# Two layers of attention and gated FFN on eight cores: three additions and two products of the FP4 quantizer on GpSimd, and alternating score buffers with a split maximum in the attention

## The chip, the cores and the metric

The kernel runs on the 8 cores of one Trainium2 chip, each with its own sequence of the batch; no core waits for another. The metric is the device time in microseconds of the slowest core. The profile is one execution, seen on the slowest core (core 3).

## The reference

Each core gets x of one sequence, 2048 by 1024, and all weights. Cut to what is computed:

```python
for attn, ffn in ((L0_attn, L0_ffn), (L1_attn, L1_ffn)):
    xn = layernorm(x)
    x = x + attn(xn) * silu(ffn(xn))
# L0_attn: causal softmax attention, 16 heads of 64
# L0_ffn:  fp4_linear(silu(fp4_linear(xn, w_gate)) * fp4_linear(xn, w_up), w_down), 2816 hidden
# fp4_linear quantizes both its operands in blocks of 16:
scale = max(abs(block)) / 6
q = GRID[searchsorted(MID, abs(x / scale))] * sign(x) * scale   # 8 grid values, 7 midpoints
# L1_attn: linear attention with a Taylor feature map, and a sliding window of 64
# L1_ffn:  gated FFN with int8 weights, 3072 hidden
```

## The kernel before

One program per core runs four phases one behind the other, with a barrier between them: `phase_l0f` (layer-0 FFN), `phase_l0a` (layer-0 attention), `phase_l1f` and `phase_l1a`.

Every operation goes through the emitter `Em`. It writes each engine's instructions in program order, and ahead of each the waits for the results that it reads and for the readers and writers of what it overwrites, found by comparing intervals of the tensors. A wait stands in its engine's queue, and all that follows on that engine is behind it. Two properties of the intervals matter here. An interval is the offset plus the span over all dimensions, the partition step among them:

```python
lo = int(ap.offset)
span = 0
for step, cnt in list(ap.ap):
    span += abs(int(step)) * (int(cnt) - 1)
hi = lo + span + 1
```

So two column ranges of one SBUF tensor overlap by it, though they share no byte, such as the two halves of a double buffer in one tensor. And a PSUM tensor always counts as a whole.

`phase_l0f` quantizes weights first: 22 tiles each of gate and up (128 by 1024) and 24 tiles of down (8 rows of 1024, 1024 and 768 columns), then 16 tiles of x behind a LayerNorm. `emit_quant` cuts each tile into slices of 512 columns (the last of a 768 tile is 256) and calls `_quant_slice` for each, with the halves of its buffers in turn. The slice: block maxima (L242), scale and its inverse (L245 to L252), the scaled values z (L253), all on VectorE; Abs and Sign on ScalarE (L257, L259); then seven comparisons against the midpoints, each with its step of the grid (`cmp`, L263), summed up by six additions (`add`, L269), with the two buffers b0 and b1 used again and again; at last the product with the scale (L285) and the one with the sign (L290). From the comparisons on, everything is on VectorE. The tile is then transposed by TensorE and evicted by ScalarE (`emit_tp8`, L298 and L305).

The FFN itself goes over 16 token tiles and 6 groups of hidden columns (five of 512, one of 256). For each group TensorE makes gate and up (L404 to L409), ScalarE and VectorE make the hidden row (L410 to L415), which is quantized as one slice, transposed, evicted and multiplied by the down weights (L421). The program order is also TensorE's: gate and up of the next group stand behind the transposes and the down products of this one.

`phase_l0a` goes over 4 groups of 4 query tiles and, for each query tile `qt`, over 16 heads. A head has a `front` (scores, maxima, exponentials) and a `tail` (normalization, transposes, product with V, output at L707); `Pipe` emits the front of head h ahead of the tail of head h-1. For `qt` of 8 and above (128 heads) the front splits the keys: A, the first 1024, in `ps_s0`, and B, the rest with the diagonal block, in `ps_s1`, for every head. The maximum of A is one reduction (L585), from which the bias of the exponential of A comes (L588, L591). The small columns m_A, md, mb and others lie in one tensor, `mrow`. The output of a head is written over its queries (`a_col` is `q_col`), and since columns of one tensor overlap by the intervals, the scores of head h+1 also wait for L707 of head h-1.

Of the kernel before, what the change touches and what calls it, by code (L numbers as in the profile page):

```python
# [11 lines left out]
ALU = mybir.AluOpType  # L12
# [217 lines left out]
def _quant_slice(em, src, dst, W, q, par):  # L230
# [37 lines left out]
    def add(dstb, a, bb, eng="dve"):  # L268
        em.op(eng, lambda e: e.tensor_tensor(out=dstb, in0=a, in1=bb, op=ALU.add),  # L269
              ins=[a, bb], outs=[dstb])  # L270
# [3 lines left out]
    add(b2, b0, b1)  # L274
    cmp(b0, 2)
    cmp(b1, 3)
    add(b3, b0, b1)
    cmp(b0, 4)
    cmp(b1, 5)
    add(b2, b2, b3)  # L280
    add(b3, b0, b1)
    cmp(b0, 6)
    add(b1, b3, b0)
    add(b0, b2, b1)
    em.op("dve", lambda e: e.tensor_tensor(  # L285
# [4 lines left out]
    em.op("dve", lambda e: e.tensor_tensor(out=dst, in0=b1, in1=b4, op=ALU.mult),  # L290
# [144 lines left out]
def phase_l0a(nc, em, es, dd, C):  # L435
# [49 lines left out]
    for t4 in range(4):  # L485
# [39 lines left out]
        for qq in range(4):  # L525
            qt = t4 * 4 + qq
            kpre = qt * 128
            for h in range(H):
                def mk(h=h, qt=qt, qq=qq, kpre=kpre):
# [9 lines left out]
                    sA = (ps_s0, ps_s1)[par] if qt < 8 else ps_s0  # L539
# [6 lines left out]
                    def front():  # L546
# [37 lines left out]
                        else:  # L584
                            em.op("dve", lambda e: e.tensor_reduce(  # L585
                                out=m_A, in_=sA[:, 0:1024], axis=AX.X, op=ALU.max),
                                ins=[sA[:]], outs=[m_A])
                            em.op("dve", lambda e: e.tensor_scalar(  # L588
                                out=mb, in0=m_A, scalar1=-scale, scalar2=None,
                                op0=ALU.mult), ins=[m_A], outs=[mb])  # L590
                            em.op("act", lambda e: e.activation(  # L591
                                out=Pb[:, pb0:pb0 + 1024], in_=ps_s0[:], func=AF.Exp,
                                scale=scale, bias=mb, accum_out=z_A),
                                ins=[ps_s0[:], mb],
                                outs=[Pb[:, pb0:pb0 + 1024], z_A])
                            for lo in range(0, b_len, 512):
                                w = min(512, b_len - lo)
                                emit_mm(em, ps_s1[:, lo:lo + w],
                                        [(q_h, k_h(1024 + lo, w))],
                                        tag=f"qkB{qt}.{h}")  # L600
                            emit_mm(em, ps_s1[:, b_len:b_len + 128],
                                    [(q_h, k_h(kpre, 128))], tag=f"qkdB{qt}.{h}")
                            em.op("dve", lambda e: e.tensor_tensor(
                                out=sdmh, in0=ps_s1[:, b_len:b_len + 128],
                                in1=mdiag, op=ALU.add),
                                ins=[ps_s1[:], mdiag], outs=[sdmh])
# [3 lines left out]
                            if b_len:  # L610
                                em.op("dve", lambda e: e.tensor_reduce(
                                    out=m_f, in_=ps_s1[:, 0:b_len], axis=AX.X,
                                    op=ALU.max), ins=[ps_s1[:]], outs=[m_f])
# [12 lines left out]
                            if b_len:  # L626
                                em.op("act", lambda e: e.activation(
                                    out=Pb[:, pb0 + 1024:pb0 + 1024 + b_len],
                                    in_=ps_s1[:, 0:b_len], func=AF.Exp,
                                    scale=scale, bias=mb, accum_out=z_d),  # L630
                                    ins=[ps_s1[:], mb],
# [818 lines left out]
```

How the kernel before makes its waits and increments, by code:

```python
            def body(e):  # L140
                for it in self.items[stream]:
                    if it[0] == "w":
                        e.wait_ge(sems[it[1]], it[2])
                    else:
                        _, fn, dom, inc, tag = it
                        instr = fn(e)
                        instr.then_inc(sems[dom], inc)
```

## Time and profile before

| what | value |
|---|---|
| median of the two runs shown | 11604.0 us (11545.19 and 11662.81) |
| the profiled execution | 11579.59 us |
| its span, first to last instruction | 11578.0 us, the slowest of 8 cores (11507.1 to 11578.0) |
| TensorE busy | 4044.2 us, 35% of the span |
| VectorE busy | 4479.6 us, 39% |
| ScalarE busy | 2170.7 us, 19% |
| GpSimd busy | 335.4 us, 3%, 416 instructions, nearly all in the last phase |
| chain that ended last | VectorE 36%, TensorE 30%, ScalarE 13%, no wait shown 13% |

Shares are taken over four phases with different limits. The phases lie one behind the other: weights and x are quantized until about 1930 us, the layer-0 FFN runs until about 3862, the layer-0 attention until about 7600, then follow the FFN and the attention of layer 1.

### The profile page before, as it was taken

The page shows a single profiled execution, that of the slowest core. Times are in us where ns is not written, and L with a number is a line of the kernel's source. Part 1 is how long each engine was busy: PE and PEld are TensorE (multiplying, and loading weights), DVE is VectorE, ACT ScalarE, POOL GpSimd, SP SyncE. Part 2 cuts the span into 40 slices and gives each one's busy share as a digit, 9 for nine tenths or more (in the row PEclk, how much of TensorE's full clock was granted, in tenths as well). Part 3 has the DMA queues.
Part 4 walks back from the last instruction along what each step waited for, and adds up shares of the span by engine and source line. Part 5 has one row for each costly group of instructions (what it writes and reads, how often), then busy time and mean ns, then how long its engine had stood idle before and what let it go on. Part 6 is the DMA issues. An engine that isn't in the chain of part 4 may idle for free.

```text
span 11578.0 us, 84907 instructions; the slowest of 8 cores (11507.1 to 11578.0 us)
## 1 busy us (share of the span) xinstructions
PE 4044.2 (35%) x19680; PEld 1960.4 (17%) x19680; DVE 4479.6 (39%) x11136; ACT 2170.7 (19%) x4482; POOL 335.4 (3%) x416
## 2 busy tenths in 40 slices
PE   0000001333333323234223333329734454444444
PEld 0000000111111101111111111216511111211111
DVE  7777766444444223223223333321123333233332
ACT  1111111111111221221222222211221111111111
POOL 0000000000000000000000000000001101011011
PEclk9999999666666656555555555558955555655655
DMA  0000000000000200000000000030110000000000
GB/s 27 24 24 24 23 18 11 6 4 4 6 4 6 75 0 29 0 0 29 0 0 22 8 1 1 1 113 16 52 49 1 25 5 1 29 1 1 29 1 19
DMA packets 54655, 199.27 MB, mean 17 GB/s; under 512 B 5888, under 2 KB 6176, under 8 KB 54176
## 3 DMA queue, kind: packets, MB, share of 16 engines
q1 hardware_dynamic: 54176, 193.85, 5.0%
q8 instruction: 183, 3.00, 0.1%
q14 instruction: 296, 2.42, 0.1%
HBM read 160.27 MB, written 33.55 MB: 17 GB/s over the span
## 4 chain that ended last, share of the span: by engine, by line
DVE 36%; PE 30%; ACT 13%; issue 13%; DMA 3%; DVEq 2%; POOL 2%; ACTq 0%; SPq 0%; POOLq 0%
DVE l0f_qb L263 6%; DVE l0f_qb L269 6%; PE l1a_psm L314 4%; PE l0a_pspr L314 4%; PE l0f_psab L314 3%; PE l0f_psdn L314 3%; ACT l0a_pt L305 3%; PE l0a_pss L314 2%; PE l0a_pstp L298 2%; PE l1a_pso L314 2%; DVEq L143 2%; PE l1f_psg L314 2%; PE l1f_psu L314 2%; PE l1f_psdn L314 2%; DVE l0f_qb L285 2%
## 5 line engine op out<-in xcount | busy, mean ns | idle before, releaser
L298 PE MATMUL l0f_pstp<-cstb_sb,l0f_scrb 128*128 128x128 bf16 x1008 | 136.0, 303 | 2955.8 <-DVE l0f_scrb L290 2955.8
L298 PE MATMUL l0a_pstp<-cstb_sb,l0a_p 128*128 128x128 bf16 x2176 | 272.7, 307 | 1697.5 <-DVE l0a_p L685 1130.8
L263 DVE TENSOR_SCALAR l0f_qb<-l0f_qy 128x512 bf16<-128x512 f32 (+1 forms) x1848 | 694.7, 412 | 301.2 <-ACT l0f_qy L257 215.6
L269 DVE TENSOR_TENSOR l0f_qb<-l0f_qb 128x512 bf16<-128x512 bf16 (+1 forms) x1584 | 652.8, 412 | 140.0 <-DVE l0f_qb L263 3.0
L298 PEld LDWEIGHTS l0f_pstp<-cstb_sb,l0f_scrb 128*128 128x128 bf16 x1008 | 93.2, 133 | 3018.1 <-issue 3018.1
L298 PEld LDWEIGHTS l0a_pstp<-cstb_sb,l0a_p 128*128 128x128 bf16 x2176 | 213.1, 138 | 1744.6 <-issue 1744.6
L585 DVE TENSOR_REDUCE l0a_mrow<-l0a_pss 128x1 f32<-128x1024 f32 x128 | 156.8, 1225 | 831.1 <-PE l0a_pss L314 829.9
L305 ACT ACTIVATE l0a_pt<-l0a_pstp 128x1024 bf16<-128x1024 bf16 (+7 forms) x384 | 298.0, 776 | 727.2 <-PE l0a_pstp L298 707.5
L257 ACT ACTIVATE l0f_qy<-l0f_qz 128x512 f32<-128x512 f32 (+1 forms) x264 | 161.5, 612 | 1348.2 <-DVE l0f_qz L253 1348.2
L314 PE MATMUL l0a_pss<-l0a_kfm,l0a_qcol 64*128 64x512 bf16 (+3 forms) x832 | 339.0, 439 | 207.7 <-ACT l0a_qcol L707 130.3
L314 PE MATMUL l0a_pspr<-l0a_pt,l0a_vtm 128*64 128x128 bf16 x2176 | 278.1, 311 | 321.3 <-ACT l0a_pt L305 321.3
L413 DVE TENSOR_TENSOR l0f_scrf<-l0f_scrf,l0f_psab 128x512 f32<-128x512 f32 x96 | 61.7, 643 | 847.0 <-PE l0f_psab L314 847.0
L314 PE MATMUL l0f_psdn<-l0f_wdq,l0f_scrb 128*128 128x512 bf16 x704 | 313.5, 622 | 87.8 <-ACT l0f_scrb L305 87.8
L314 PEld LDWEIGHTS l0a_pspr<-l0a_pt,l0a_vtm 128*64 128x64 bf16 x2176 | 224.9, 168 | 380.9 <-issue 380.9
L1158 PE MATMUL l1a_pstp<-cstb_sb,l1a_pw 128*128 128x128 bf16 x512 | 74.9, 300 | 580.9 <-POOL l1a_pw L1150 580.9
L794 DVE TENSOR_TENSOR l1f_h3fm<-l1f_sg,l1f_psu 128x256 bf16<-128x256 f32 x192 | 80.9, 421 | 454.3 <-PE l1f_psu L314 447.9
L554 DVE TENSOR_TENSOR l0a_sdm<-l0a_pss,cstf_sb 128x128 f32<-128x128 f32 x128 | 37.3, 292 | 503.0 <-PE l0a_pss L314 498.0
L314 PE MATMUL l0f_psab<-l0f_wgq,l0f_xqfm 128*128 128x512 bf16 (+1 forms) x768 | 225.9, 450 | 1.3 <-ACT l0f_xqfm L305 1.3
L591 ACT ACTIVATE l0a_p<-l0a_pss,l0a_mrow 128x1024 bf16<-128x1024 f32 x128 | 142.9, 1116 | 403.3 <-DVE l0a_mrow L588 399.8
L314 PE MATMUL l1f_psg<-l1f_xnfm,l1f_wg 128*128 128x256 bf16 x1536 | 216.2, 288 | 1.4 <-ACT l1f_xnfm L305 1.4
L1145 DVE TENSOR_REDUCE l1a_mrow<-l1a_pw 128x2 f32<-128x512 bf16 x128 | 87.8, 686 | 331.5 <-ACT l1a_pw L1141 331.5
L314 PE MATMUL l1f_psu<-l1f_xnfm,l1f_wu 128*128 128x256 bf16 x1536 | 215.8, 288 | 0.0
(246 smaller groups left out, 8447.1 us busy)
## 6 DMA issues: line engine op xcount, KB each, us to landing
l0a_xw<-x SPq DMA_DIRECT2D x32, 512.0 KB, 4.9
l1a_xw<-x SPq DMA_DIRECT2D x32, 512.0 KB, 4.7
l0f_scrf<-wg SPq DMA_DIRECT2D x22, 512.0 KB, 4.1
l0f_scrf<-wu SPq DMA_DIRECT2D x22, 512.0 KB, 4.0
l0f_scrf<-wd SPq DMA_DIRECT2D x16, 512.0 KB, 3.8
l0f_scrf<-x SPq DMA_DIRECT2D x16, 512.0 KB, 3.7
g<-l0f_scrf SPq DMA_DIRECT2D x16, 512.0 KB, 2.6
l0a_gw<-g SPq DMA_DIRECT2D x16, 512.0 KB, 4.5
```

Of the source, the lines that this page charges most:

```text
L143: e.wait_ge(sems[it[1]], it[2])
L257: em.op("act", lambda e: e.activation(out=y, in_=z, func=AF.Abs), ins=[z], outs=[y])
L263: em.op(eng, lambda e: e.tensor_scalar(out=dstb, in0=y, scalar1=MID[j], scalar2=WJ[j], op0=ALU.is_gt, op1=ALU.mult), ins=[y], outs=[dstb])
L269: em.op(eng, lambda e: e.tensor_tensor(out=dstb, in0=a, in1=bb, op=ALU.add), ins=[a, bb], outs=[dstb])
L285: em.op("dve", lambda e: e.tensor_tensor(out=b1.rearrange("p (f b) -> p f b", b=16), in0=b0.rearrange("p (f b) -> p f b", b=16), in1=scale ...
L298: last = e.transpose(ps_tp[:, j * 128:(j + 1) * 128], in_=src_bf[:, j * 128:(j + 1) * 128], identity=ident)
L305: if evac != "act" else e.activation(out=dst3, in_=src3, func=AF.Copy),
L314: last = e.matmul(ps_ap, lhsT=l, rhs=r, start=(start and i == 0), stop=(stop and i == n - 1))
L585: em.op("dve", lambda e: e.tensor_reduce(out=m_A, in_=sA[:, 0:1024], axis=AX.X, op=ALU.max), ins=[sA[:]], outs=[m_A])
L591: em.op("act", lambda e: e.activation(out=Pb[:, pb0:pb0 + 1024], in_=ps_s0[:], func=AF.Exp, scale=scale, bias=mb, accum_out=z_A), ins=[ps_ ...
L794: em.op("dve", lambda e, pu=pu, hc=hc: e.tensor_tensor(out=h3fm[:, hc * 256:(hc + 1) * 256], in0=sg[:], in1=pu[:, 0:256], op=ALU.mult), in ...
L1145: em.op("dve", lambda e, Pwp=Pwp, zw2=zw2: e.tensor_reduce(out=zw2, in_=Pwp.rearrange("p (h w) -> p h w", w=256), axis=AX.X, op=ALU.add), ...
```

## The change

It has two parts, in two functions.

In `_quant_slice` five of the operations go to GpSimd: the three additions that sum a pair b0 + b1, the product with the scale and the product with the sign. The other three additions stay on VectorE. The buffers and the order of the operations stay as they are.

In `phase_l0a`, for `qt` of 8 and above, A lies in the score buffer of the head's parity and B in the other (`sA`, `sB`). The maximum of A is taken by two reductions of 512 columns, the second into `md`; the bias is made from both by one operation, and a new one puts the larger of the two into m_A. The diff, without the lines in which `ps_s1` only becomes `sB`:

```diff
@@ _quant_slice
     cmp(b0, 0)
     cmp(b1, 1)
-    add(b2, b0, b1)
+    add(b2, b0, b1, "pool")
     cmp(b0, 2)
     cmp(b1, 3)
-    add(b3, b0, b1)
+    add(b3, b0, b1, "pool")
     cmp(b0, 4)
     cmp(b1, 5)
-    add(b2, b2, b3)
-    add(b3, b0, b1)
+    add(b2, b2, b3, "dve")
+    add(b3, b0, b1, "pool")
     cmp(b0, 6)
-    add(b1, b3, b0)
-    add(b0, b2, b1)
-    em.op("dve", lambda e: e.tensor_tensor(
+    add(b1, b3, b0, "dve")
+    add(b0, b2, b1, "dve")
+    em.op("pool", lambda e: e.tensor_tensor(
         out=b1.rearrange("p (f b) -> p f b", b=16),
         in0=b0.rearrange("p (f b) -> p f b", b=16),
         in1=scaleb.broadcast_to([P, nb, 16]), op=ALU.mult),
         ins=[b0, scaleb], outs=[b1])
-    em.op("dve", lambda e: e.tensor_tensor(out=dst, in0=b1, in1=b4, op=ALU.mult),
+    em.op("pool", lambda e: e.tensor_tensor(out=dst, in0=b1, in1=b4, op=ALU.mult),
           ins=[b1, b4], outs=[dst])
@@ phase_l0a
-                    sA = (ps_s0, ps_s1)[par] if qt < 8 else ps_s0
+                    sA = (ps_s0, ps_s1)[par]
+                    sB = (ps_s1, ps_s0)[par]
...
                             em.op("dve", lambda e: e.tensor_reduce(
-                                out=m_A, in_=sA[:, 0:1024], axis=AX.X, op=ALU.max),
+                                out=m_A, in_=sA[:, 0:512], axis=AX.X, op=ALU.max),
                                 ins=[sA[:]], outs=[m_A])
+                            em.op("dve", lambda e: e.tensor_reduce(
+                                out=md, in_=sA[:, 512:1024], axis=AX.X, op=ALU.max),
+                                ins=[sA[:]], outs=[md])
                             em.op("dve", lambda e: e.tensor_scalar(
-                                out=mb, in0=m_A, scalar1=-scale, scalar2=None,
-                                op0=ALU.mult), ins=[m_A], outs=[mb])
+                                out=mb, in0=m_A, scalar1=md, scalar2=-scale,
+                                op0=ALU.max, op1=ALU.mult),
+                                ins=[m_A, md], outs=[mb])
+                            em.op("dve", lambda e: e.tensor_tensor(
+                                out=m_A, in0=m_A, in1=md, op=ALU.max),
+                                ins=[m_A, md], outs=[m_A])
                             em.op("act", lambda e: e.activation(
-                                out=Pb[:, pb0:pb0 + 1024], in_=ps_s0[:], func=AF.Exp,
+                                out=Pb[:, pb0:pb0 + 1024], in_=sA[:], func=AF.Exp,
                                 scale=scale, bias=mb, accum_out=z_A),
-                                ins=[ps_s0[:], mb],
+                                ins=[sA[:], mb],
                                 outs=[Pb[:, pb0:pb0 + 1024], z_A])
...
```

## Rows read from the trace of the kernel before

**Rows 1.** Busy time by stretch: us, PE, PEld, DVE, ACT, POOL busy, PEclk.

```profile
0.00:1475.00 1475.00, 67.06 (x528) 50.91 (x528) 1139.54 (x2872) 224.90 (x346) 0.20 (x4) 1.00 0.08 24
...
1917.00:3862.00 1945.00, 734.97 (x2600) 292.01 (x2600) 858.78 (x2157) 234.83 (x421) 0.00 (x0) 0.66 0.01 4
...
5350.00:7553.00 2203.00, 694.24 (x4044) 403.85 (x4042) 674.59 (x2092) 592.44 (x1265) 1.57 (x16) 0.52 0.01 4
```

**Rows 2.** Groups by line, whole span: busy us, mean ns, idle before and releaser.

```profile
L314 PE MATMUL l0a_pss<-l0a_kfm,l0a_qcol 64*128 64x512 bf16 (+3 forms) x832 | 339.0, 439 | 207.7 <-ACT l0a_qcol L707 130.3 <-ACT l0a_p L591 8.4 <-DVE l0a_mrow L633 2.1
...
L285 DVE TENSOR_TENSOR l0f_qb<-l0f_qb,l0f_qsc 128x512 bf16<-128x512 bf16 (+1 forms) x264 | 176.4, 668 | 28.2 <-DVE l0f_qb L269 0.9
...
L1150 POOL TENSOR_TENSOR l1a_pw<-l1a_pw,l1a_mrow 128x512 bf16<-128x512 bf16 x128 | 133.0, 1039 | 315.8 <-DVE l1a_mrow L1148 315.8
...
L1071 POOL CAST l1a_kv1b<-l1a_kv 128x260 bf16<-128x260 f32 x64 | 25.6, 400 | 2245.2 <-DVE l1a_kv L1067 2207.2 <-PE l1a_pso L314 38.0
```

**Rows 3.** Timeline of a weight tile: start us, us, engine, line, idle before.

```profile
306.22 0.76 DVE L263 TENSOR_SCALAR l0f_qb<-l0f_qy 128x512 bf16<-128x512 f32 x2 [0.83 <-ACT l0f_qy L257]
307.09 0.43 DVE L269 TENSOR_TENSOR l0f_qb<-l0f_qb 128x512 bf16<-128x512 bf16 x1
307.62 0.76 DVE L263 TENSOR_SCALAR l0f_qb<-l0f_qy 128x512 bf16<-128x512 f32 x2
...
311.28 0.95 DVE L269 TENSOR_TENSOR l0f_qb<-l0f_qb 128x512 bf16<-128x512 bf16 x2
312.34 0.69 DVE L285 TENSOR_TENSOR l0f_qb<-l0f_qb,l0f_qsc 128x512 bf16<-128x512 bf16 x1
313.13 0.42 DVE L290 TENSOR_TENSOR l0f_scrb<-l0f_qb 128x512 bf16<-128x512 bf16 x1
...
314.26 0.18 DVE L245 TENSOR_SCALAR l0f_qsc<-l0f_qam 128x32 f32<-128x32 f32 x1
...
314.92 1.02 ACT L305 ACTIVATE l0f_wgq<-l0f_pstp 128x1024 bf16<-128x1024 bf16 x1 [8.29 <-PE l0f_pstp L298]
...
316.28 0.63 ACT L257 ACTIVATE l0f_qy<-l0f_qz 128x512 f32<-128x512 f32 x1 [0.33 <-DVE l0f_qz L253]
```

**Rows 4.** Timeline of the layer-1 attention, around a GpSimd product.

```profile
9445.79 0.17 DVE L1148 RECIPROCAL l1a_mrow<-l1a_mrow 128x2 f32<-128x2 f32 x1
9446.10 1.04 POOL L1150 TENSOR_TENSOR l1a_pw<-l1a_pw,l1a_mrow 128x512 bf16<-128x512 bf16 x1 [2.06 <-DVE l1a_mrow L1148]
9447.24 0.69 DVE L1132 TENSOR_REDUCE l1a_mrow<-l1a_swin 128x2 f32<-128x512 f32 x1 [1.28 <-POOL l1a_pw L1150]
...
9447.28 0.59 PE L1158 MATMUL l1a_pstp<-cstb_sb,l1a_pw 128*128 128x128 bf16 x4 [5.66 <-POOL l1a_pw L1150]
```

**Rows 5.** Timeline of the FFN, the transposes behind a quantized slice.

```profile
2440.72 0.58 PE L298 MATMUL l0f_pstp<-cstb_sb,l0f_scrb 128*128 128x128 bf16 x4 [12.00 <-DVE l0f_scrb L290]
```

**Rows 6.** Timeline of the quantization of x, start of a LayerNorm on VectorE.

```profile
1913.82 1.22 DVE L190 TENSOR_REDUCE l0f_stats<-l0f_scrf 128x1 f32<-128x1024 f32 x1 [3.60 <-ACT l0f_scrf L187]
```

**Rows 7.** Timeline of the layer-0 attention, query tiles above 7, one head.

```profile
6510.90 1.22 DVE L585 TENSOR_REDUCE l0a_mrow<-l0a_pss 128x1 f32<-128x1024 f32 x1 [6.78 <-PE l0a_pss L314]
...
6512.23 0.15 DVE L588 TENSOR_SCALAR l0a_mrow<-l0a_mrow 128x1 f32<-128x1 f32 x1
...
6512.54 1.12 ACT L591 ACTIVATE l0a_p<-l0a_pss,l0a_mrow 128x1024 bf16<-128x1024 f32 x1 [3.19 <-DVE l0a_mrow L588]
...
6514.66 0.69 DVE L611 TENSOR_REDUCE l0a_mrow<-l0a_pss 128x1 f32<-128x512 f32 x1
...
6515.72 0.16 DVE L620 TENSOR_TENSOR l0a_mrow<-l0a_mrow 128x1 f32<-128x1 f32 x1
...
6519.64 0.21 DVE L677 TENSOR_SCALAR l0a_mrow<-l0a_mrow 128x1 f32<-128x1 f32 x1
```

**Rows 8.** Chain that ended last, in the FFN: start us, us, what.

```profile
2442.26 3.57 PE l0f_psdn L314 x8
2445.83 4.23 PE l0f_psab L314 x16
```

More of the change, by code:

```diff
@@ L597, in front @@
                                 w = min(512, b_len - lo)
-                                emit_mm(em, ps_s1[:, lo:lo + w],
+                                emit_mm(em, sB[:, lo:lo + w],
                                         [(q_h, k_h(1024 + lo, w))],
                                         tag=f"qkB{qt}.{h}")
-                            emit_mm(em, ps_s1[:, b_len:b_len + 128],
+                            emit_mm(em, sB[:, b_len:b_len + 128],
                                     [(q_h, k_h(kpre, 128))], tag=f"qkdB{qt}.{h}")
                             em.op("dve", lambda e: e.tensor_tensor(
-                                out=sdmh, in0=ps_s1[:, b_len:b_len + 128],
+                                out=sdmh, in0=sB[:, b_len:b_len + 128],
                                 in1=mdiag, op=ALU.add),
-                                ins=[ps_s1[:], mdiag], outs=[sdmh])
+                                ins=[sB[:], mdiag], outs=[sdmh])
                             em.op("dve", lambda e: e.tensor_reduce(
@@ L611, in front @@
                                 em.op("dve", lambda e: e.tensor_reduce(
-                                    out=m_f, in_=ps_s1[:, 0:b_len], axis=AX.X,
-                                    op=ALU.max), ins=[ps_s1[:]], outs=[m_f])
+                                    out=m_f, in_=sB[:, 0:b_len], axis=AX.X,
+                                    op=ALU.max), ins=[sB[:]], outs=[m_f])
                                 em.op("dve", lambda e: e.tensor_tensor(
@@ L628, in front @@
                                     out=Pb[:, pb0 + 1024:pb0 + 1024 + b_len],
-                                    in_=ps_s1[:, 0:b_len], func=AF.Exp,
+                                    in_=sB[:, 0:b_len], func=AF.Exp,
                                     scale=scale, bias=mb, accum_out=z_d),
-                                    ins=[ps_s1[:], mb],
+                                    ins=[sB[:], mb],
                                     outs=[Pb[:, pb0 + 1024:pb0 + 1024 + b_len], z_d])
```

## The prediction

> **What bounds the kernel now.** I read the stretches by stage first [rows 1]. The first stretch quantizes weights: VectorE is busy 1139.5 of 1475 us, TensorE 67 and GpSimd nothing. In the third (the layer-0 FFN) no engine is full: VectorE has 859 of 1945 us, TensorE 735. The same holds for the second half of the layer-0 attention, where VectorE has 675 of 2203. So the question in those two is what waits for what, and the reader should next look at the order of the instructions.
>
> In a weight tile VectorE goes from one operation to the next with some 0.1 us between them, and its only real stall is 0.83 us on ScalarE's Abs [rows 3]; the stage is VectorE's own chain. In the FFN the whole step is one chain: TensorE had been idle for 12.00 us when the transposes of the quantized slice started, and it was VectorE's last operation that released it [rows 5]. The gate products of the next step stand behind those transposes in TensorE's queue, so whatever lengthens a slice there lengthens the kernel. In the attention it is the same: before the reduction at L585 VectorE sat idle for 6.78 us until TensorE had made the scores [rows 7], and these wait in turn for the output of the head two before (L707, below), so one head follows the other serially.
>
> **The five operations that move to GpSimd.** 264 slices are quantized [rows 2]; by the loops 136 of weights, 32 of x, 96 of the FFN's hidden rows. 24 of them are 256 wide, 240 are 512 wide. In each, three of the six additions and the two final products leave VectorE.
>
> *Price of one.* No GpSimd addition of this shape is in the trace. The nearest are the 128x512 products at L1150, 1039 ns, two inputs, bf16 [rows 2]. A bound from below is the one-input conversion at L1071, 400 ns for 260 elements. I take 1.04, the same operation class and size. The handovers are shown by the same pair: VectorE's L1148 ends at 9445.96 and GpSimd starts at 9446.10 (0.14); GpSimd ends at 9447.14 and VectorE starts at 9447.24 (0.10), TensorE at 9447.28 (0.14) [rows 4]. GpSimd after its own result isn't shown; I take 0.10, as for VectorE after GpSimd, with 0.24 as the upper end.
>
> The Trainium skill (GPSIMD Engine Reference, section 3.1) gives 4497 ns for such an addition over 2048 fp32 elements against VectorE's 2293, and advises against elementwise work there. A quarter of it is an estimate of 1.12 us each, 0.08 more than the row; by it the sum below would be some 90 us higher.
>
> *The three additions are not hidden.* Each reads b0 and b1, and the comparison that comes next on VectorE overwrites b0. So VectorE waits, and all its later work is queued behind that wait. The third also waits for VectorE's addition just ahead of it, since it overwrites b3. In the trace the second comparison ends at 306.98 and the third starts at 307.62: 0.64 with VectorE's addition between [rows 3]. After: 0.14 + 1.04 + 0.10 = 1.28. Each costs 0.64, a slice 1.92, whatever the stage: 240 x 1.92 = +461 us.
>
> *The two products* could run beside the next slice. But the emitter's intervals count the partition step, so the two halves of each double buffer look overlapping to it: the write of scaleb at L245 of the next slice waits for GpSimd's read of it in the first product. What comes of that depends on what follows:
>
> Within a tile (84 times): VectorE's last addition ends at 312.23 and the next L245 starts at 314.26, 2.03 later, with both products and the reduction at L242 between. After: the reduction still runs, but L245 starts 0.14 + 1.04 + 0.10 = 1.28 after that addition: -0.75. 84 x -0.75 = -63.
>
> From one weight tile to the next (60 wide): the transposes and ScalarE's eviction (L305) stand ahead of the next Abs in ScalarE's queue. Now the eviction ends at 315.94 and Abs starts at 316.28 after 0.33 idle [rows 3]. The end of the second product moves from 1.32 after the last addition (313.55) to 0.14 + 1.04 + 0.10 + 1.04 = 2.32, so the eviction comes 1.00 later and Abs 1.00 - 0.33 = 0.67 later than now: the gain turns into a wait on ScalarE. 60 x 0.67 = +40.
>
> Behind an x tile (16): LayerNorm's reduction already waits 3.60 us for ScalarE's square, which is queued behind that eviction [rows 6]. All of the 1.00 counts: +16.
>
> In the FFN (80 wide) VectorE has nothing to do meanwhile, and the transposes wait for the second product [rows 5]. It ends 1.00 later here too: +80.
>
> The 24 narrow slices are taken at half of these (an estimate): 24 x 0.96 + 16 x 0.50 = +31. Layer-0 FFN with its quantization: 461 - 63 + 40 + 16 + 80 + 31 = +565 us.
>
> **The attention, query tiles 8 to 15 (128 heads).** The exchange of the two score buffers by parity I cost at nothing. The A scores of the next head stand in TensorE's queue behind the last head's transposes and products, and their idle time is put down to L707 (130.3 us) and only 8.4 to an exponential that still reads a score buffer [rows 2]. So 8.4 is the most that it can gain; if the new buffer were not free in time, the wait would be for L627, which ScalarE runs before the L305 and L707 that TensorE waits for anyway.
>
> The split reduction costs. Now L585 starts at 6510.90, lasts 1.22, L588 takes 0.15, and the exponential starts at 6512.54 [rows 7]. The two halves both wait for the whole buffer, so neither starts earlier. After: 0.69 + 0.10 + 0.69 instead of 1.22 (a half as L611's 512 columns, the gap as between dependent VectorE operations, 307.52 to 307.62 [rows 3]) is 0.26 more; the scaled maximum has two operands (0.21 as L677 instead of 0.15), 0.06; the maximum that repairs m_A takes 0.16, as L620, and its gap 0.10, and the exponential waits for it too, since columns of mrow look overlapping to the emitter. That is 0.58 a head, on the chain: 128 x 0.58 = +74 us. Bounds: 0.32 if the exponential need not wait for the repair (41 us), 0.68 with another gap (87 us).
>
> **Sum.** 565 + 74 = +639 on the profiled execution's 11579.6 us: 12,219, say 12,220. That execution lies 0.2% below the median of the two runs shown (11604.0), between them.
>
> **Rivals.**
>
> *A, the forecast:* each addition is a round trip that VectorE waits out. Chance 0.62, by itself 12,130 to 12,310.
>
> *B, GpSimd's work beside VectorE's slows both.* Nothing in the trace runs such a pair at once. In A the second product runs beside L245 to L249 of the next slice. Lower bound zero, upper bound a whole product: 84 x 1.04 = 87 us, as between weight tiles ScalarE's wait covers it and in the FFN VectorE is idle. 12,240 to 12,310, or with a dearer broadcast product (VectorE's own takes 0.26 more than an addition, 0.69 against 0.43 [rows 3]; 240 x 0.26 = 62) 12,370. Chance 0.25. The Trainium skill (SBUF — State Buffer, section "Who interferes with whom") says that a VectorE instruction in a two-port mode or with two inputs from SBUF and a GpSimd instruction that reads SBUF exclude each other for the whole instruction. By it this rival would hold; no row of before shows it either way.
>
> *C, TensorE's clock in the FFN stays low.* The granted clock is 0.66 there and 0.52 in the attention [rows 1], and the change makes TensorE idle longer. For it: less activity. Against: it rises inside each burst (eight products in 3.57 us, 446 ns each, then sixteen in 4.23, 264 each [rows 8]) after 12 idle us already, and the burst is unchanged. If it stayed low: 16 x 0.18 x 80 = 230 us more, 12,450. Chance 0.07.
>
> *D, the other side: not slower.* If a GpSimd operation costs what the one-input conversion does (0.40), an addition is back after 0.64, as now; L245 comes 84 x (2.03 - 0.64) = 117 us earlier in all, the second product ends 0.28 earlier than now, 96 x 0.28 = 27, and Abs between weight tiles follows it and loses its 0.33 of idle time, 60 x 0.61 = 37. These 181 less the 74 of the attention give 11,470. Per 0.1 us of the price the sum moves by 720 / 10 for the additions, 8 for L245 and 31 for the second product, 111 us: it crosses 2% at about 0.67 and zero at about 0.47. The two-input row says 1039 in the mean of 128, so D has 0.06.
>
> **From the cases to the numbers.** The likeliest is A, 12,220. Low end: a price of 0.95 takes 100 off, 12,100. High end: B's 12,370 with handovers of 0.24 behind GpSimd's own result (156 x 0.14 = 22), 12,400. That leaves out C above (0.07), D below (0.06) and some 0.07 for prices beyond these ends: two in ten. A measurement of this kernel can tell about 2% from no change. A, B and C are over 2% (232 us) slower: 0.94; D lies mostly within: 0.05 same, 0.01 faster.
>
> **What would show it.** Right: GpSimd has 1320 more instructions, L269's additions among them at about 1.04 us; VectorE idles some 1.28 us before the comparisons behind each; Abs of a tile's first slice idles no more between weight tiles, ScalarE going straight from L305 to it; the weight and x stretch grows by some 308 us, the FFN by some 257, the attention's second half by 74 (heads 0.58 longer), everything else by nothing. Wrong: a GpSimd time far from 1.04 (the sum moves by 110 us per 0.1), the additions' waits shorter than the operation itself, L245 not waiting for GpSimd, or FFN products that lose the higher clock.

## The result, and the profile after

The change makes the kernel slower: 12335.76 us in the median of 11 runs (12306.68 to 12495.48) against 11602.14 us of before (10 runs, 11516.98 to 11662.81). The ratio is 1.065, 95% interval 1.0612 to 1.0692, taken from the fast runs alone (the longest of the 11, 12495.48, has the cores of one die at a lower clock and isn't among them). The profiled execution took 12320.55 us, its span 12319.0 us.

Where it went is read best from marks that both traces have: the first gate product of the FFN, the last Silu over the down products (L428), and the first and last reduction of the A scores in the attention (L585, now L586). In us:

| stretch | before | after | difference | forecast |
|---|---|---|---|---|
| start to first gate product (weights, x) | 1942.8 | 2343.8 | +401.0 | +308 |
| from there to the last L428 (FFN) | 1919.5 | 2227.4 | +307.9 | +257 |
| to the first A reduction | 1496.0 | 1479.6 | -16.4 | 0 |
| first to last A reduction (128 heads) | 2173.6 | 2259.6 | +86.0 | +74 |
| the rest | 4046.2 | 4008.6 | -37.6 | 0 |
| span | 11578.0 | 12319.0 | +741.0 | +639 |

The third and fifth stretches run the same instructions in both kernels; in the experiments below, where they are also untouched, they lie between -31 and +67 us off those of before. So experiments are compared by the stretches that they touch, not by the span alone.

First the busy time by stretch, of after (us, then PE, PEld, DVE, ACT and POOL busy, granted clock, DMA share, GB/s), to hold against [rows 1]:

```profile
0.00:1790.00 1790.00, 67.17 (x528) 51.08 (x528) 860.54 (x2190) 216.16 (x345) 749.50 (x684) 1.00 0.06 20
2344.00:4571.00 2227.00, 715.30 (x2592) 288.10 (x2590) 623.59 (x1632) 231.07 (x416) 504.25 (x480) 0.63 0.01 4
6050.00:8331.00 2281.00, 682.41 (x4009) 399.05 (x4009) 719.49 (x2345) 590.11 (x1264) 1.57 (x16) 0.52 0.01 4
```

In the first line VectorE is busy for 48% of a stretch that grew by a fifth, where it was 77%: work left it, and it waits instead. The second shows the same in the FFN. The third shows the attention with some 45 us more of VectorE work, and the same clock as before.

One term of the FFN's difference is in no sum of the forecast: how long TensorE's own instructions take. The same 2592 instructions of TensorE were busy for 734 us of that stretch in before and for 715 on the core above. On core 1 of the same execution it was 677, and the FFN took 2190 us instead of 2227; five others were like it. The same view of core 1:

```profile
2344.00:4535.00 2191.00, 676.86 (x2592) 278.94 (x2592) 623.49 (x1632) 231.93 (x418) 504.22 (x480) 0.65 0.01 4
```

The stretch less TensorE's busy time is steadier: 1184 to 1185 us in before and 1511 to 1514 in after, on the six cores whose records are complete. So all but TensorE's time grew by 326 us in the FFN, and the 308 are what is left after the 18 us by which TensorE was shorter on the profiled core.

The groups by line of after, whole span (busy us, mean ns of one | idle before and what ended it), say what VectorE waits for:

```profile
L269 POOL TENSOR_TENSOR l0f_qb<-l0f_qb 128x512 bf16<-128x512 bf16 (+1 forms) x792 | 874.4, 1104 | 2640.3 <-DVE l0f_qb L263 2276.5 <-DVE l0f_qb L269 363.8
L263 DVE TENSOR_SCALAR l0f_qb<-l0f_qy 128x512 bf16<-128x512 f32 (+1 forms) x1848 | 695.1, 412 | 1372.9 <-POOL l0f_qb L269 1092.7 <-ACT l0f_qy L257 278.8 <-ACT l0f_qb L259 1.0
...
L290 POOL TENSOR_TENSOR l0f_scrb<-l0f_qb 128x512 bf16<-128x512 bf16 (+1 forms) x264 | 292.0, 1106 | 38.7 <-POOL l0f_qb L285 1.3
L285 POOL TENSOR_TENSOR l0f_qb<-l0f_qb,l0f_qsc 128x512 bf16<-128x512 bf16 (+1 forms) x264 | 267.8, 1015 | 453.9 <-DVE l0f_qb L269 453.9
```

VectorE's comparisons wait 1092.7 us for GpSimd's additions, more than the 874.4 us that these run: no part of one is hidden. The timeline of a weight tile, of after (start us, us, engine, line, idle before), shows one such trip after the other, and then the products; it answers [rows 3]:

```profile
320.06 0.76 DVE L263 TENSOR_SCALAR l0f_qb<-l0f_qy 128x512 bf16<-128x512 f32 x2 [1.40 <-POOL l0f_qb L269]
320.97 1.15 POOL L269 TENSOR_TENSOR l0f_qb<-l0f_qb 128x512 bf16<-128x512 bf16 x1 [1.01 <-DVE l0f_qb L263]
322.22 0.76 DVE L263 TENSOR_SCALAR l0f_qb<-l0f_qy 128x512 bf16<-128x512 f32 x2 [1.40 <-POOL l0f_qb L269]
322.90 0.42 DVE L269 TENSOR_TENSOR l0f_qb<-l0f_qb 128x512 bf16<-128x512 bf16 x1
323.52 1.15 POOL L269 TENSOR_TENSOR l0f_qb<-l0f_qb 128x512 bf16<-128x512 bf16 x1 [1.41 <-DVE l0f_qb L269]
...
325.66 0.95 DVE L269 TENSOR_TENSOR l0f_qb<-l0f_qb 128x512 bf16<-128x512 bf16 x2
326.53 0.68 DVE L242 TENSOR_REDUCE l0f_qam<-l0f_scrf 128x32 f32<-128x512 f32 x1
326.75 1.05 POOL L285 TENSOR_TENSOR l0f_qb<-l0f_qb,l0f_qsc 128x512 bf16<-128x512 bf16 x1 [2.08 <-DVE l0f_qb L269]
327.91 0.18 DVE L245 TENSOR_SCALAR l0f_qsc<-l0f_qam 128x32 f32<-128x32 f32 x1 [0.71 <-POOL l0f_qb L285]
327.95 1.15 POOL L290 TENSOR_TENSOR l0f_scrb<-l0f_qb 128x512 bf16<-128x512 bf16 x1
328.20 0.35 DVE L248 RECIPROCAL l0f_qr<-l0f_qsc 128x32 f32<-128x32 f32 x1
328.66 0.48 DVE L249 TENSOR_SCALAR l0f_qr<-l0f_qr 128x32 f32<-128x32 f32 x1
...
330.36 1.02 ACT L305 ACTIVATE l0f_wgq<-l0f_pstp 128x1024 bf16<-128x1024 bf16 x1 [12.04 <-PE l0f_pstp L298]
331.28 0.62 ACT L257 ACTIVATE l0f_qy<-l0f_qz 128x512 f32<-128x512 f32 x1
```

The first comparisons end at 320.82, GpSimd starts 0.15 later, takes 1.15, and VectorE is back at 322.22: 1.40 idle. The last two lines show what the forecast said of the weight tiles: ScalarE goes from L305 straight to the next Abs, which had 0.33 of idle time in between before. One line was in no forecast: L249, 128x32, took 0.18 before and takes 0.48 here.

In the FFN, the timeline of after shows TensorE's transposes waiting for both products; before they waited 12.00 us [rows 5]:

```profile
2813.80 1.05 POOL L285 TENSOR_TENSOR l0f_qb<-l0f_qb,l0f_qsc 128x512 bf16<-128x512 bf16 x1 [1.74 <-DVE l0f_qb L269]
2814.99 1.15 POOL L290 TENSOR_TENSOR l0f_scrb<-l0f_qb 128x512 bf16<-128x512 bf16 x1
...
2816.29 0.58 PE L298 MATMUL l0f_pstp<-cstb_sb,l0f_scrb 128*128 128x128 bf16 x4 [15.51 <-POOL l0f_scrb L290]
```

And one head of the attention, timeline of after, to hold against [rows 7]:

```profile
7004.90 0.58 PE L314 MATMUL l0a_pss<-l0a_kfm,l0a_qcol 64*128 64x512 bf16 x1 [0.62 <-ACT l0a_qcol L715]
...
7006.32 0.69 DVE L586 TENSOR_REDUCE l0a_mrow<-l0a_pss 128x1 f32<-128x512 f32 x1 [6.68 <-PE l0a_pss L314]
...
7007.12 0.69 DVE L589 TENSOR_REDUCE l0a_mrow<-l0a_pss 128x1 f32<-128x512 f32 x1
7007.92 0.21 DVE L592 TENSOR_SCALAR l0a_mrow<-l0a_mrow 128x1 f32<-128x1 f32 x1
7008.23 0.16 DVE L596 TENSOR_TENSOR l0a_mrow<-l0a_mrow 128x1 f32<-128x1 f32 x1
...
7008.54 1.11 ACT L599 ACTIVATE l0a_p<-l0a_pss,l0a_mrow 128x1024 bf16<-128x1024 f32 x1 [3.90 <-DVE l0a_mrow L596]
```

From the first reduction to the exponential 2.22 us, where it was 1.64: the 0.58 of the forecast, and the exponential is released by L596, the repair of m_A, as it said.

### The profile page after: what moved, and what is told of

It is laid out like the page before. It is cut to its first block, busy times and chain, and to the rows that moved or that the text cites. A ratio compares the mean times of both kernels' runs of the same rounds, so it can differ in the third digit from the quotient of the medians.

```text
span 12319.0 us, 88149 instructions; the slowest of 8 cores (12265.0 to 12319.0 us)
## 1 busy us (share of the span) xinstructions
PE 3964.4 (32%) x19680; PEld 1935.2 (16%) x19680; DVE 3958.9 (32%) x10072; ACT 2158.7 (18%) x4482; POOL 1770.0 (14%) x1736
## 4 chain that ended last, share of the span: by engine, by line
PE 28%; DVE 26%; issue 16%; ACT 13%; POOL 13%; DMA 3%; DVEq 2%; ACTq 0%; SPq 0%; POOLq 0%
POOL l0f_qb L269 7%; PE l1a_psm L314 4%; PE l0a_pspr L314 4%; DVE l0f_qb L263 3%; PE l0f_psab L314 3%; DVE l0f_qb L269 3%; PE l0f_psdn L314 2%; ACT l0a_pt L305 2%; POOL l0f_qb L285 2%; PE l0a_pss L314 2%; PE l1a_pso L314 2%; PE l0a_pstp L298 2%; POOL l0f_scrb L290 2%; DVEq L143 2%; PE l1f_psg L314 1%
## 5 line engine op out<-in xcount | busy, mean ns | idle before, releaser
L269 POOL TENSOR_TENSOR l0f_qb<-l0f_qb 128x512 bf16<-128x512 bf16 (+1 forms) x792 | 874.4, 1104 | 2640.3 <-DVE l0f_qb L263 2276.5
L263 DVE TENSOR_SCALAR l0f_qb<-l0f_qy 128x512 bf16<-128x512 f32 (+1 forms) x1848 | 695.1, 412 | 1372.9 <-POOL l0f_qb L269 1092.7
L305 ACT ACTIVATE l0a_pt<-l0a_pstp 128x1024 bf16<-128x1024 bf16 (+7 forms) x384 | 297.7, 775 | 724.2 <-PE l0a_pstp L298 705.0
L586 DVE TENSOR_REDUCE l0a_mrow<-l0a_pss 128x1 f32<-128x512 f32 x128 | 88.5, 692 | 844.4 <-PE l0a_pss L314 842.9
L1079 POOL CAST l1a_kv1b<-l1a_kv 128x260 bf16<-128x260 f32 x64 | 25.6, 400 | 2250.6 <-DVE l1a_kv L1075 2212.6
L269 DVE TENSOR_TENSOR l0f_qb<-l0f_qb 128x512 bf16<-128x512 bf16 (+1 forms) x792 | 325.2, 411 | 57.5 <-DVE l0f_qb L269 2.3
L285 POOL TENSOR_TENSOR l0f_qb<-l0f_qb,l0f_qsc 128x512 bf16<-128x512 bf16 (+1 forms) x264 | 267.8, 1015 | 453.9 <-DVE l0f_qb L269 453.9
L290 POOL TENSOR_TENSOR l0f_scrb<-l0f_qb 128x512 bf16<-128x512 bf16 (+1 forms) x264 | 292.0, 1106 | 38.7 <-POOL l0f_qb L285 1.3
L305 ACT ACTIVATE l0f_scrb<-l0f_pstp 128x512 bf16<-128x512 bf16 x96 | 53.9, 562 | 1032.0 <-PE l0f_pstp L298 1032.0
```

The source lines that it names most:

```text
L263: em.op(eng, lambda e: e.tensor_scalar(out=dstb, in0=y, scalar1=MID[j], scalar2=WJ[j], op0=ALU.is_gt, op1=ALU.mult), ins=[y], outs=[dstb])
L285: em.op("pool", lambda e: e.tensor_tensor(out=b1.rearrange("p (f b) -> p f b", b=16), in0=b0.rearrange("p (f b) -> p f b", b=16), in1=scal ...
L290: em.op("pool", lambda e: e.tensor_tensor(out=dst, in0=b1, in1=b4, op=ALU.mult), ins=[b1, b4], outs=[dst])
L305: if evac != "act" else e.activation(out=dst3, in_=src3, func=AF.Copy),
L586: em.op("dve", lambda e: e.tensor_reduce(out=m_A, in_=sA[:, 0:512], axis=AX.X, op=ALU.max), ins=[sA[:]], outs=[m_A])
```

## The experiments

The two theories that are tested: **1**, the forecast, by which the loss is the round trips that VectorE waits out, because b0 and b1 are used again; **2**, that GpSimd's work beside VectorE's slows one of them or both. Of each kernel the first and second of the stretches above are given as "weights and x" and "FFN", as differences to the profiled execution of before. Each kernel was run once, the version that keeps TensorE fed four times.

**Additions alone.** The kernel before with the three additions on GpSimd.

```diff
-    add(b2, b0, b1)
+    add(b2, b0, b1, "pool")
...
-    add(b3, b0, b1)
+    add(b3, b0, b1, "pool")
...
-    add(b3, b0, b1)
+    add(b3, b0, b1, "pool")
```

> Before with the three additions alone on GpSimd; products and attention as before. The changed kernel's trace has an addition at 1.15 us, and 0.20 instead of 0.10 us ahead of the third. Theory (each is a round trip that VectorE waits out, the same in every stage): a wide slice 3 x (1.15 + 0.24 - 0.64) + 0.10 = 2.35 longer; weights and x +385 us, FFN +200 us, all +590, some 12,170. Rival (the two parts of the quantizer's change get in each other's way, and the additions alone cost only what the prediction took, 1.92 a slice): +485.

Measured: 12168.75 us, with 11546.39 of before on the same chip. Weights and x +396.8, FFN +240.2. The additions alone make most of the loss, as theory 1 has it. From the first comparison to the end of the last addition a wide slice takes 8.44 us in the mean, where it took 6.03 before, and a narrow one 5.67 instead of 4.32. For weights and x that is 160 x 2.41 + 8 x 1.35 = 396, as measured; for the FFN 80 x 2.41 + 16 x 1.35 = 214. (The 0.06 above the 2.35 that were expected are a second handover of 0.20, last section.) The other 26 of the FFN are TensorE's, which was busy for 25 us longer than in before. The view by stretch, from mark to mark:

```profile
2340.00:4499.00 2159.00, 758.79 (x2592) 300.80 (x2590) 724.67 (x1824) 231.05 (x416) 307.46 (x288) 0.64 0.01 4
```

**Products alone.** The kernel before with the last two products on GpSimd.

```diff
-    em.op("dve", lambda e: e.tensor_tensor(
+    em.op("pool", lambda e: e.tensor_tensor(
         out=b1.rearrange("p (f b) -> p f b", b=16),
...
-    em.op("dve", lambda e: e.tensor_tensor(out=dst, in0=b1, in1=b4, op=ALU.mult),
+    em.op("pool", lambda e: e.tensor_tensor(out=dst, in0=b1, in1=b4, op=ALU.mult),
```

> Before with the two final products alone on GpSimd; additions and attention as before. Theory: within a tile L245 comes 0.73 earlier and L249 takes 0.30 longer beside the second product (84 x -0.43), Abs behind a weight tile 0.84 later (60), an x tile 1.17 (16) and an FFN slice 1.17 (80 and half of it 16 times): weights and x +33, FFN +104, all +137 us. Rival (L249's 0.30 has another cause and goes away here): weights and x +8 and L249 at 0.18 everywhere. Rival (products are hidden beside the next slice, no cost): FFN 0.

Measured: 11763.15 us (before 11546.39). Weights and x +23.9, FFN +109.0, and 124 with TensorE's busy time taken out, which was 718 us here. The FFN pays, since VectorE has nothing else to do there; in the weights the products nearly break even. What L249 does there is shown by its group of the view by tile (count, then ns min/median/max), of before and of this kernel:

```profile
L249 DVE TENSOR_SCALAR l0f_qr<-l0f_qr x264: 174/181/183, 9.0 to 3852.4; 128x32 f32<-128x32 f32 x132
```

```profile
L249 DVE TENSOR_SCALAR l0f_qr<-l0f_qr x264: 174/481/581, 9.5 to 3984.6; 128x32 f32<-128x32 f32 x132
```

It stays at 181 ns with the additions alone. So it is the product beside it that holds it up: in the weight tile above L249 ends at 329.14 and the product L290 at 329.10, and in the FFN of after, where no product is under way then (2803.28), L249 takes 0.18. A second case is in the last experiment.

**No buffer used twice.** The additions and products on GpSimd, but each comparison into a buffer of its own and the scales of alternate slices in two tensors, so that nothing on VectorE waits for the additions before the sum.

```diff
-    b0, b1, b2, b3, b4 = (q[k][:, o:o + W] for k in ("b0", "b1", "b2", "b3", "b4"))
+    b4 = q["b4"][:, 0:W]
...
+    c0, c1, c2, c3, c4, c5, c6 = (q["c%d" % i][:, 0:W] for i in range(7))
+    cmp(c0, 0)
+    cmp(c1, 1)
+    add(c0, c0, c1, "pool")
...
+    cmp(c4, 4)
+    cmp(c5, 5)
+    add(c4, c4, c5, "pool")
+    cmp(c6, 6)
+    add(c0, c0, c2, "dve")
+    add(c4, c4, c6, "dve")
+    add(c0, c0, c4, "dve")
...
```

> The quantizer of the changed kernel, but every comparison writes a buffer of its own and the scales of the two halves are separate tensors, so that no comparison and no L245 waits for GpSimd; attention as before. Theory 1 (the reuse of b0 and b1 makes the round trips): GpSimd adds beside the comparisons, a slice is 0.4 us shorter up to its last addition and 1.7 within a tile; weights and x about -110 us, FFN about +56, all -50 us. Theory 2 (VectorE's comparisons and a GpSimd addition that reads two operands can't run at once): comparisons stretch from 0.43 to over 1 us or the additions do, the slice stays about 2 us longer than before; all +350 to +550 us.

Measured: 11889.17 us (before 11546.39). Weights and x +107.3, FFN +157.5, together +265 where after has +709. Neither theory alone gives that. The timeline of a weight tile of this kernel:

```profile
323.59 4.34 DVE L263 TENSOR_SCALAR l0f_qc<-l0f_qy 128x512 bf16<-128x512 f32 x7 [0.90 <-ACT l0f_qy L257]
324.49 1.20 POOL L269 TENSOR_TENSOR l0f_qc<-l0f_qc 128x512 bf16<-128x512 bf16 x1 [2.84 <-DVE l0f_qc L263]
326.12 1.20 POOL L269 TENSOR_TENSOR l0f_qc<-l0f_qc 128x512 bf16<-128x512 bf16 x1 [0.43 <-DVE l0f_qc L263]
327.74 1.20 POOL L269 TENSOR_TENSOR l0f_qc<-l0f_qc 128x512 bf16<-128x512 bf16 x1 [0.43 <-DVE l0f_qc L263]
327.85 2.23 DVE L269 TENSOR_TENSOR l0f_qc<-l0f_qc 128x512 bf16<-128x512 bf16 x3
```

The waits are gone: the seven comparisons stand in one block. But the block lasts 4.34 us, with GpSimd beside it. The groups by line of the same kernel say it of all of them:

```profile
L263 DVE TENSOR_SCALAR l0f_qc<-l0f_qy 128x512 bf16<-128x512 f32 (+1 forms) x1848 | 1102.0, 666 | 299.1 <-ACT l0f_qy L257 297.8 <-ACT l0f_qb L259 1.2
```

A comparison takes 666 ns in the mean where it took 412 in after, while VectorE's waits for GpSimd's additions come to some 17 us in all. The mean mixes two kinds, as the view by tile shows (count, then ns min/median/max):

```profile
L263 DVE TENSOR_SCALAR l0f_qc<-l0f_qy x1848: 279/420/1376, 12.9 to 4120.4; 128x512 bf16<-128x512 f32 x172, 128x256 bf16<-128x256 f32 x13
```

Most comparisons still take 0.42 us. But beside 715 of GpSimd's 720 additions in wide slices one instruction of VectorE is held up: two comparisons and one addition in a slice, which take 1.37 us instead of 0.42 and end 0.28 after GpSimd's addition. From the first comparison to the end of the last addition a slice takes 6.49 us here (323.59 to 330.08), 8.36 in after (332.01 to 340.37, the slice after the one above), 6.01 before (306.22 to 312.23). So the buffers that are used again account for 1.87 of after's 2.35 us. The 0.48 that stay are the other engine's: VectorE has three additions of 0.43 less to do, and is slowed by more than these in what is left to it. In after itself that hindrance has nothing to act on during the additions, because VectorE stands still while they run (695.1 us for the comparisons, 412 ns each).

**Additions with a short second operand.** The additions alone again, with the second operand broadcast from its first 32 columns instead of read from all 512; the sums leave out the others.

```diff
+    def addb(dstb, a, bb):
+        em.op("pool", lambda e: e.tensor_tensor(
+            out=dstb.rearrange("p (f b) -> p f b", b=16),
+            in0=a.rearrange("p (f b) -> p f b", b=16),
+            in1=bb[:, 0:nb].broadcast_to([P, nb, 16]), op=ALU.add),
+            ins=[a, bb], outs=[dstb])
...
-    add(b2, b0, b1)
+    addb(b2, b0, b1)
```

> As the run with the additions alone on GpSimd, but their second operand is 32 columns broadcast to 512 as in the product with the scale; the sums are therefore wrong, the sizes and the order are not. Theory (an addition costs 1.15 instead of the 1.04 of the row I used because it reads two full operands): 1.05 us an addition, some 100 us in all less than the run with full operands, +490. Rival (bf16 alone, or the operation, makes it 1.15): 1.15 and +590.

Measured: 12178.48 us (before 11546.39), weights and x +346.7, FFN +210.8: 79 us less in the two than the additions with two full operands. Their groups in the view by tile, of the additions alone and of this kernel:

```profile
L269 POOL TENSOR_TENSOR l0f_qb<-l0f_qb x792: 665/1148/1149, 13.3 to 4493.2; 128x512 bf16<-128x512 bf16 x186, 128x256 bf16<-128x256 bf16 x12
```

```profile
L273 POOL TENSOR_TENSOR l0f_qb<-l0f_qb x792: 613/1046/1047, 13.6 to 4413.8; 128x512 bf16<-128x512 bf16 x186, 128x256 bf16<-128x256 bf16 x12
```

1.148 us against 1.046: the second full operand costs 0.10 us, for the same addition. 720 x 0.102 + 72 x 0.052 = 77 us, as measured in the stretches. The span says nothing of it here: the untouched rest was 59 us longer than before's in this execution, and 28 shorter in that of the additions alone.

**The attention alone.** All of the change in `phase_l0a`, the quantizer as before.

```diff
-                    sA = (ps_s0, ps_s1)[par] if qt < 8 else ps_s0
+                    sA = (ps_s0, ps_s1)[par]
+                    sB = (ps_s1, ps_s0)[par]
...
-                                out=m_A, in_=sA[:, 0:1024], axis=AX.X, op=ALU.max),
+                                out=m_A, in_=sA[:, 0:512], axis=AX.X, op=ALU.max),
...
+                                out=md, in_=sA[:, 512:1024], axis=AX.X, op=ALU.max),
...
+                                out=m_A, in0=m_A, in1=md, op=ALU.max),
```

> Before with the attention's part of the change alone. Theory (the split reduction lengthens each of 128 heads by 0.58 us on the chain, the alternating buffers nothing): the stretch from the first to the last A reduction +74 us, FFN unchanged. Rival (the alternating buffers cost or gain as well, since that stretch grew by 86 in the changed kernel): more than 80.

Measured: 11655.75 us (before 11542.15, median of 7 on that chip). The 128 heads +85.5, as in after (+86.0); weights and x -0.9, FFN -8.8.

**Alternating buffers alone.** The same without the split: one reduction over 1024 columns, as before.

```diff
-                    sA = (ps_s0, ps_s1)[par] if qt < 8 else ps_s0
+                    sA = (ps_s0, ps_s1)[par]
+                    sB = (ps_s1, ps_s0)[par]
...
-                                out=Pb[:, pb0:pb0 + 1024], in_=ps_s0[:], func=AF.Exp,
+                                out=Pb[:, pb0:pb0 + 1024], in_=sA[:], func=AF.Exp,
```

> Before with the alternating score buffers alone, one reduction over 1024 columns as before. Theory: 0, at most 8 us of gain, in the stretch from the first to the last A reduction. Rival: the 12 us by which the changed kernel's attention grew more than 74.

Measured: 11635.56 us (before 11542.15). The 128 heads +14.1, so the split is worth 85.5 - 14.1 = 71. (The FFN, which is untouched, took 13 us longer, TensorE being busy for 747 us there.) TensorE's timeline, of before and then of this kernel, where the A scores of a head start:

```profile
6509.49 0.58 PE L314 MATMUL l0a_pss<-l0a_kfm,l0a_qcol 64*128 64x512 bf16 x1 [0.51 <-ACT l0a_qcol L707]
```

```profile
6507.80 2.15 PE L314 MATMUL l0a_pss<-l0a_kfm,l0a_qcol 64*128 64x512 bf16 x4 [0.62 <-ACT l0a_qcol L708]
```

The same release, 0.11 us later. In the list of instructions these products now also wait for TensorE's own earlier products in the same buffer, in 124 of the 128 heads (15 before), because the buffer held the B scores of the head ahead. That wait is met long before, and still it costs the 0.11 us: before shows it without the change, as its 15 heads with the second wait start 0.62 us after the release and the other 109 0.51. 109 x 0.11 = 12 of the 14.

**A version that keeps TensorE fed.** The forecast says that the FFN is one chain because gate and up of the next group stand behind the transposes. Here they are emitted ahead of them, with their Silu; the Silu over the down products and the store of a token tile come behind the quantization of the next tile's first group, ahead of its transposes. `products` makes gate, up and their Silu of one group, `store` the end of a token tile. The quantizer is that of before.

```diff
+    steps = [(tt, hg, W) for tt in range(NT) for hg, W in HGS]
+    def products(i):
...
+    products(0)
+    for i, (tt, hg, W) in enumerate(steps):
...
+        emit_quant(em, h3f[:, 0:W], h3q[:, 0:W], W, qs)
+        if i + 1 < len(steps):
+            products(i + 1)
+        if hg == 0 and tt:
+            store(tt - 1)
...
+        emit_tp8(em, h3q, ps_tp_next(), dst3, ident, nblk=nb)
...
+    store(NT - 1)
```

> Before with the FFN's gate and up products, and their Silu, written one group ahead of the transposes and down products of the group at hand; nothing moved to GpSimd, attention as before. Theory (the FFN is one chain only because the next products stand behind the transposes in TensorE's queue): VectorE's own work, 11.7 us a wide group, sets the step instead of 20; the FFN falls from 1920 to 1050 to 1150 us, all about -800, some 10,800. Rival (TensorE, ScalarE or a false overlap of scrf sets the step): less than half of that.

Measured: 10793.1 us (median of 4; before 11542.15), ratio 0.932, interval 0.9264 to 0.9379: faster than both kernels. The FFN takes 1100.7 us where it took 1919.5. Busy time in that stretch (columns as above):

```profile
1942.00:3043.00 1101.00, 671.13 (x2592) 275.89 (x2592) 833.55 (x2112) 229.50 (x417) 0.00 (x0) 0.78 0.02 8
```

VectorE does the same work as before, but in 1101 us instead of 1920; TensorE's granted clock is 0.78. The timeline of a group shows why:

```profile
2506.03 0.68 DVE L425 TENSOR_TENSOR l0f_scrf<-l0f_scrf,l0f_psab 128x512 f32<-128x512 f32 x1
...
2506.26 0.58 PE L298 MATMUL l0f_pstp<-cstb_sb,l0f_scrb 128*128 128x128 bf16 x4 [6.67 <-DVE l0f_scrb L290]
...
2511.16 2.42 PE L314 MATMUL l0f_psab<-l0f_wgq,l0f_xqfm 128*128 128x512 bf16 x8
```

The hidden row of the next group (L425) is made at 2506.03, before the transposes of this one start, since its products are already there; VectorE's next stop is only ScalarE's Abs. That TensorE's speed no longer matters shows on core 0 of the same execution: it was busy for 716 us there at a granted clock of 0.71, and the FFN took the same 1100.

**The same, with the change's quantizer.**

```diff
-    add(b2, b0, b1)
+    add(b2, b0, b1, "pool")
...
-    em.op("dve", lambda e: e.tensor_tensor(out=dst, in0=b1, in1=b4, op=ALU.mult),
+    em.op("pool", lambda e: e.tensor_tensor(out=dst, in0=b1, in1=b4, op=ALU.mult),
```

> The same reordered FFN with the changed kernel's quantizer; attention as before. Theory (in the FFN the two products on GpSimd cost 1.17 a slice only because nothing else could run): here VectorE goes on with the next group, so an FFN slice pays 2.35 for the additions and gets 1.24 back less about 0.3 of contention, +1.4, FFN +125 us against the reordered kernel instead of +308; weights and x +401 as in the changed kernel. Rival (the products cost the same wherever they stand): FFN +300.

Measured: 11284.31 us (before 11542.15). Weights and x +401.4, as in after; FFN 1266.0 us, +165 against the version without GpSimd. Timeline where the products meet the next slice:

```profile
2862.90 0.69 DVE L242 TENSOR_REDUCE l0f_qam<-l0f_scrf 128x32 f32<-128x512 f32 x1
2863.54 1.15 POOL L290 TENSOR_TENSOR l0f_scrb<-l0f_qb 128x512 bf16<-128x512 bf16 x1
2863.76 0.97 DVE L245 TENSOR_SCALAR l0f_qsc<-l0f_qam 128x32 f32<-128x32 f32 x1 [0.17 <-DVE l0f_qam L242]
2864.83 0.35 DVE L248 RECIPROCAL l0f_qr<-l0f_qsc 128x32 f32<-128x32 f32 x1
```

Here it is L245 that falls into the sign product: 0.97 us instead of 0.18, and it ends at 2864.73, 0.04 after the product (2864.69). From the last addition to L248 VectorE takes 2.64 us (2862.19 to 2864.83), and 3.17 in the version without GpSimd. So where VectorE sets the pace, moving the products gives it 0.53 us a slice, 0.79 being taken back by this stall; the three additions cost about 2.36 as everywhere. 80 x (2.36 - 0.53) = 146, and the narrow slices come on top. The 165 are more than the 125 that were expected: the stall takes 0.79 where 0.3 was assumed.

## Why the prediction was right

The direction, the mechanism and the ranking of the stages held; 12335.76 lies within 12,100 to 12,400, some 116 above the 12,220. The steps in turn:

- **The additions are not hidden: right, but mis-sized.** Forecast 461 + 24 x 0.96 = 484 us. The waits in after are 1092.7 us in 792; the 72 of narrow slices at about 0.92 (0.665 and the two handovers) leave 1.426 for each of the 720 wide ones. 3 x 1.426 - 3 x 0.64 = 2.36 instead of 1.92; over all slices (8.40 instead of 6.03 us for a wide one, 5.58 instead of 4.32 for a narrow one) it is 568 + 30 = 598. Of the 0.44 more a slice, 3 x 0.11 is the price: I took 1.04 from L1150 [rows 2], whose second operand is two columns wide, where an addition with two full operands takes 1.15. That the two read different amounts could be seen in the row's names (one input is the small `mrow`), and the short-operand run shows it to be the cause. The other 0.1 is the handover ahead of the third addition (0.20 instead of 0.14) and now and then a later return (325.13 instead of 324.77 in the tile above). By a page of the Trainium skill (GPSIMD Engine Reference, section 3.1) the estimate was 1.12 each; the trace puts the addition nearer to that than to the row that I chose.
- **The two products: right in all four places** (which slice waits for what, to 0.2 us). Within a tile L245 starts 1.30 after the last addition (1.28 forecast). Between weight tiles Abs comes 0.62 later (0.67): 326.61 to 331.28 against 312.23 to 316.28 before. The second product ends 2.49 after that addition (2.32). Behind an x tile LayerNorm's reduction idles 5.98 (start at 2309.89), where before the two products and 3.60 stood (1.32 + 3.60): 1.06 later (1.00). In the FFN the transposes wait for it. Products in all: forecast 565 - 484 = 81. What the two stretches grew beyond the additions is 401 + 308 - 598 = 111, and 129 without TensorE's 18. The parts come near that: -61 within tiles, 25 for L249 (next step), 37 and 17 behind the tiles, 94 in the FFN and some 10 for its narrow slices (an estimate, half of a wide one's) are 122.
- **Rival B came true in part.** The product holds VectorE's L249 up by 0.30, 84 x 0.30 = 25 us, more than half of what these parts have beyond the 81; the bound was 87. A section of the Trainium skill (SBUF — State Buffer, "Who interferes with whom") has VectorE instructions in a two-port mode and GpSimd's reads exclude each other for a whole instruction. The runs agree where they show it: L245 and L249 end 0.04 after the product that they fall into, and L242, a reduction, runs beside a product in its usual 0.68; in which mode L245 and L249 run, no run shows. B's larger part, two engines at once during the additions, could not show in after, since VectorE waits there anyway; it does when the waits are taken away (412 to 666 ns a comparison). The forecast also said that nothing in the trace of before runs such a pair at once. That was missed: four times in the layer-1 attention VectorE copies beside GpSimd's product, as the timeline of before shows:

```profile
9165.14 0.41 DVE L1191 COPY l1a_kprev<-l1a_kcol 128x1024 bf16<-128x1024 bf16 x1
9165.36 1.07 POOL L1150 TENSOR_TENSOR l1a_pw<-l1a_pw,l1a_mrow 128x512 bf16<-128x512 bf16 x1 [2.71 <-DVE l1a_mrow L1148]
9165.46 1.27 DVE L1195 COPY l1a_vprev<-l1a_v 128x1024 bf16<-128x1024 bf16 x1
```

The two copies are of one size. The first starts ahead of the product and takes 0.41 us; the second starts behind it, takes 1.27 (each of the four times) and ends some 0.3 after the product. So the trace of before already showed that B is real.

- **The split of the maximum: right.** 0.58 a head on the row, 71 us by the difference of two runs, 74 forecast.
- **The exchange of the buffers at nothing: wrong by 14 us.** I asked which data could come late and found none, which held; the start after the release is 0.11 later with one more wait in the queue.
- **The clock, rival C: did not come.** The granted clock of the FFN is 0.63 against 0.66, the stretch being longer; TensorE's busy time there fell (715 us, and 677 on core 1, against 734; with the additions alone it was 759), and single gate products keep their spread, 272/379/635 ns (min, median, max) against 272/380/634 before.
- **Rival D: not.** GpSimd's two-input operations took 1.05 to 1.15 us, and the one-input conversion (0.40) was no guide to them.

The sum as measured: 598 + 111 + 86 = 795, less 54 in the stretches that run the same instructions, is 741 on the span. The forecast was 639; the 156 between that and 795 are 114 of the additions, 30 of the products and 12 of the attention. All three were taken too low, and the 54 belong to no step of the forecast: without them the profiled execution would have come to some 12,375, still within the range but near its end. That the time lies so near to 12,220 is in part luck.

## What to carry to other kernels

An operation moved to another engine is only off the path if nothing behind it on the first engine touches its operands: count the buffers before counting the instructions, because a buffer that is used again two operations later turns each moved operation into a round trip. With the buffers freed it still has to be asked whether the two engines can work at once; here one instruction of VectorE beside each of GpSimd's additions was held until that had ended, and VectorE lost more by this than it had saved. Where no engine is full and one serial chain crosses all of them, as in this FFN, the order in which the work is emitted was worth 819 us, while work taken off the busiest engine made it slower.

## What the runs showed of the hardware

- GpSimd takes 1.15 us for a 128x512 bf16 addition or product of two full operands, 1.05 with the second one broadcast from 32 columns, and 0.665 and 0.62 for the same two over 256 columns.
- A VectorE instruction that is held up by GpSimd does not show it as idle time; its own duration grows. A 128x32 operation (L245) went from 0.18 to 0.97 us and ended 0.04 after GpSimd's, a 128x512 comparison from 0.42 to 1.37, ending 0.28 after it. The reduction L242 (0.68) and the reciprocal L248 (0.35) took beside GpSimd's product what they take alone.
- GpSimd starts 0.15 us behind its own result (327.80 to 327.95) and behind VectorE's comparison, but 0.20 behind VectorE's addition ahead of the third one (323.32 to 323.52). The third addition waits for an earlier result of GpSimd's own too, long there, and the first two don't. With the additions alone the second one has that wait as well and starts 0.20 behind VectorE's comparison, so the 0.06 go with the wait and not with what VectorE did. Not every second wait has this price: the product L285 waits for VectorE and ScalarE and starts 0.14 behind VectorE.
- With a second wait, for earlier products of its own and met long before, TensorE started its products 0.62 instead of 0.51 us after the same release: in 124 heads with the alternating buffers, and in 15 heads of before, where 109 have one wait.
